# A fused attention and expert kernel: front in another order, batch 1's attention ahead of step 3, probabilities in one store

**Trace summary.** How to read it: one execution, slowest core, us unless ns; L and a number is a source line. 1 busy time by engine, 2 the same in 40 slices (tenths; PEclk the granted TensorE clock), 3 DMA queues, 4 the chain that set the end, 5 groups by cost and what they waited for, 6 DMA issues and landing times.

```text
span 91.8 us, 1499 instructions
## 1 busy us (share of the span) xinstructions
PE 86.8 (95%) x429; PEld 70.1 (76%) x429; DVE 63.8 (70%) x180; ACT 63.4 (69%) x134; POOL 64.8 (71%) x75
## 2 busy tenths in 40 slices
PE   5999999799999999999899999999999999999960
PEld 4597999688776767687788888888888888888940
DVE  0378799889997997565666956569667998664040
ACT  2465477899799999887446743598996959742210
POOL 6058655999967899999992681089996698995000
PEclk9999999999999999999999999999999999999998
DMA  1968991000199400000000004990000030000012
GB/s 24 323 192 313 420 423 38 0 0 5 33 296 386 203 0 0 0 0 7 0 0 4 0 7 161 375 368 14 0 0 7 0 114 4 0 0 0 0 42 72
DMA packets 3416, 8.80 MB, mean 96 GB/s; under 512 B 720, under 2 KB 1360, under 8 KB 3280
## 3 DMA queue, kind: packets, MB, share of 16 engines
q1 hardware_dynamic: 3120, 8.49, 25.7%
q10 hardware_dynamic: 288, 0.22, 0.8%
HBM read 8.15 MB, written 0.56 MB: 95 GB/s over the span
## 4 chain that ended last, share of the span: by engine, by line
PE 62%; POOL 14%; DMA 9%; ACT 7%; DVE 2%; issue 2%; SPq 1%; DVEq 0%; ACTq 0%
POOL hid_lo L308 8%; PE H1a L768 7%; PE H2a L768 7%; PE H2b L768 7%; PE H1b L768 7%; POOL w_lo L302 5%; DMA par_a<-params_a 4%; PE Yb L797 4%; DMA spread_b<-scratch 4%; PE Yb L799 4%; PE Yb L801 4%; PE Ya L797 3%; PE Ya L799 3%; PE Ya L801 3%; DMA scratch<-prob_t 2%
## 5 line engine op out<-in xcount | busy, mean ns | idle before, releaser
L308 POOL TENSOR_TENSOR hid_lo<-hid,hid_hi 128x512 fp32r<-128x512 f32 x31 | 39.5, 1298 | 10.4 <-ACT hid_hi L449 10.3
L449 ACT ACTIVATE hid_hi<-hid 128x512 fp32r<-128x512 f32 x32 | 19.2, 622 | 1.4 <-DVE hid L605 1.4
L302 POOL TENSOR_TENSOR w_lo<-w_raw,w_hi 128x384 fp32r<-128x384 f32 x16 | 16.1, 1016 | 2.1 <-DVE x_n L552 1.0
L598 DVE TENSOR_TENSOR glu<-silu,H2a 128x512 f32<-128x512 f32 x16 | 10.9, 683 | 7.7 <-ACT silu L443 5.1
L598 DVE TENSOR_TENSOR glu<-silu,H2b 128x512 f32<-128x512 f32 x15 | 10.2, 682 | 4.0 <-ACT silu L443 3.3
L605 DVE TENSOR_TENSOR hid<-glu,PBa 128x512 f32<-128x512 f32 x16 | 10.9, 682 | 2.8 <-POOL hid_lo L308 1.8
L443 ACT ACTIVATE silu<-H1b 128x512 f32<-128x512 f32 x15 | 8.9, 592 | 5.3 <-PE H1b L768 5.1
L443 ACT ACTIVATE silu<-H1a 128x512 f32<-128x512 f32 x16 | 9.5, 591 | 3.3 <-PE H1a L768 3.2
L605 DVE TENSOR_TENSOR hid<-glu,PBb 128x512 f32<-128x512 f32 x16 | 10.6, 682 | 0.1
L768 PE MATMUL H1a<-x_hi,w_hi 128*128 128x512 f32 (+1 forms) x17 | 7.0, 411 | 0.5 <-ACT x_hi L384 0.5
L290 POOL TENSOR_TENSOR rstd<-var_eps,minus_half 128x4 f32<-128x4 f32 (+1 forms) x4 | 3.5, 871 | 5.3 <-DVE var_eps L515 5.2
(11 more groups left out here) (218 smaller groups left out, 209.5 us busy)
## 6 DMA issues: line engine op xcount, KB each, us to landing
spread_b<-scratch SPq DMA_DIRECT2D x5, 512.0 KB, 5.1
w_raw<-weights SPq DMA_DIRECT2D x3, 768.0 KB, 6.2
spread_b<-scratch SPq DMA_DIRECT2D x1, 1024.0 KB, 7.0
w_raw<-weights SPq DMA_DIRECT2D x2, 384.0 KB, 4.0
x_in<-x SPq DMA_DIRECT2D x2, 256.0 KB, 3.6
spread_b<-scratch SPq DMA_DIRECT2D x2, 256.0 KB, 3.6
out<-x_n SPq DMA_DIRECT2D x1, 256.0 KB, 2.0
out<-x_n SPq DMA_DIRECT2D x2, 128.0 KB, 1.7
```

Of the source, the lines that this page charges most:

```text
L302: pool.tensor_tensor(out=w_lo[:, h], in0=w_raw[:, h], in1=w_hi[:, h], op=ALU.subtract).then_inc(s_wlo, 1)
L308: pool.tensor_tensor(out=hid_lo[:, s % RING], in0=hid[:, s % SHORT], in1=hid_hi[:, s % RING], op=ALU.subtract).then_inc(s_hlo, 1)
L449: act.activation(hid_hi[:, s % RING], hid[:, s % SHORT], ACT.Copy).then_inc(s_hhi, 1)
L598: dve.tensor_tensor(glu[:, s % RING], silu[:, s % SHORT], H2[bank_of(s)][:], ALU.mult).then_inc(s_glu, 1)
```

**Old kernel.**

- median of 3 runs: 93.21 us (93.06 to 94.0)
- the profiled execution's own time: 93.59 us, span in the trace 91.8 us
- granted TensorE clock: 0.997
- PE busy: 86.8 us (95%)
- DVE, ACT, POOL busy: 63.8, 63.4, 64.8 us
- PE busy by stretch: 0 to 8, 8 to 14.3, 14.3 to 20.2 us: 8.00 of 8, 6.29 of 6.3, 5.43 of 5.9 us
- 20.2 to 50, 50 to 84, 84 to 91.8 us: 29.50 of 29.8, 34.00 of 34, 4.69 of 7.8 us

**Task.**

```python
x = x + tanh(g_xattn[0]) * attention(layernorm(x), ctx, Wq, bq, Wk, bk, Wv, bv)   # one head, scale 128**-0.5
n = layernorm(x)
scores = n @ gate_w.T                                   # 8 experts
top, idx = top_k(scores, 2)
probs = one_hot(idx) weighted by softmax(top)           # 8 probabilities a token, 6 of them zero
h1, h2 = halves of einsum('btd,ehd->bteh', n, w12)      # 256 hidden each
y = sum over experts of probs * einsum('bteh,edh->bted', silu(h1) * h2, w3)
x = x + tanh(g_ffn[0]) * y
```

**Modification.**

- Front: x's columns of batch 0 are transposed and copied in two halves, the tanh of the gates comes earlier, and the copy of the centred gate weights moves from VectorE to ScalarE. Batch 1's transposes and half of its score matmuls move ahead of the first normalised transposes; the matmuls of x with the gate weights move behind the transposes of the second half, and their result is read from PSUM (the copy on ScalarE goes away). VectorE takes the score tiles 2 and 3 ahead of the values, and in batch 1 normalises the second half ahead of the first maxima.
- GpSimd splits both parts of weights 0 and 1 ahead of batch 1's variance; the power for the first half of batch 0's second norm comes ahead of batch 1's power. `HIGH_BY_POOL` is (0, 1, 6, 7) for (0, 5, 6, 7).
- Batch 1's exponential columns are copied by VectorE (`exp_columns_1`, ahead of batch 0's index search) for ScalarE, and its attention stands ahead of `up(3)` for behind it. `places` loses its last operation, which comes behind `glu_step(0)`; `gap(0)` and `probabilities(0)` come one step later.
- The probabilities go to DRAM in one store of 128 rows of 32 values for four, and the loads pick the tokens up in four pieces a row (512 bytes an expert) for one of 2048 bytes an expert; `bring` undoes the order in its read.
- `down(0)` stands behind `up(10)` for `up(9)`, and so on to step 15; from step 17 on the order is the old one. In step 6 `bring` stands behind the weights' copies. In step 13 `x2_low` stands ahead of the hidden step.

```diff
@@ -39,10 +39,12 @@
 PARTS_0 = (1, 1, 2, 4)
...
 LOW_BY_VECTOR = STEPS - 1
-HIGH_BY_POOL = (0, 5, 6, 7)
+FIRST_BROUGHT = 6
+HIGH_BY_POOL = (0, 1, 6, 7)
 HALF_COLS = [slice(0, TOK // 2), slice(TOK // 2, TOK)]
@@ -66,9 +68,9 @@
-    if s < 9:
+    if s < 10:
         return 0
-    return s - 8 if s < 16 else s - 7
+    return s - 9 if s < 16 else {16: 8}.get(s, s - 7)
@@ -153,7 +155,7 @@
         prob_t = sb("prob_t", [P, B, P // 4])
-        spread_b = sb("spread_b", [P, E, TOK])
+        spread_b = sb("spread_b", [P, 4, E * P])
         silu = sb("silu", [P, SHORT, TOK])
@@ -176,14 +178,13 @@
         ps_k, ps_a, ps_c, ps_v = H1[0], H1[1], H2[0], H2[1]
-        ps_vc, ps_g = H2[1], Y[1][:, 0:E]
-        ps_xg = H2[0][:, 0:T * E]
-        ps_x = [PB[0], Y[1]]
+        ps_vc, ps_g = H2[1], H2[0][:, 0:E]
+        ps_x = [[PB[0], PB[0], Y[1], Y[1]], [Y[1]] * T]
         ps_sim = [[PB[1], Y[0], H1[0], H1[1]], [Y[1]] * T]
...
-        ps_og = Y[0][:, 0:T * E].rearrange("p (i n) -> p i n", n=E)
+        ps_og, ps_xg = (Y[0][:, k * T * E:(k + 1) * T * E].rearrange("p (i n) -> p i n", n=E) for k in range(2))
         ps_x2 = [[PB[1], PB[1], PB[0], PB[0]], [Y[1]] * T]
@@ -251,21 +251,21 @@
                 sp.wait_ge(s_pp, b + 1)
-                for q in range(4):
-                    sp.dma_start(place.rearrange("e (i q t) -> q (e i) t", i=T, q=4)[q],
-                                 prob_t[q * P // 4:(q + 1) * P // 4, b]).then_inc(landed, 16)
-                sp.wait_ge(landed, 16 * 4)
+                sp.dma_start(place, prob_t[:, b]).then_inc(landed, 16)
+                sp.wait_ge(landed, 16)
+            def load_probs(first, n, place):
+                rows = place.rearrange("(q r) t -> q (r t)", q=4)[:, first * P:(first + n) * P]
+                return sp.dma_start(spread_b[:, :, first * P:(first + n) * P], rows.unsqueeze(0).broadcast_to([P, 4, n * P]))
...
                 e = sum(PARTS_0[:q])
-                sp.dma_start(spread_b[:, e:e + n],
-                             scratch_0[e:e + n].unsqueeze(0).broadcast_to([P, n, TOK])).then_inc(s_spread_0[q], 16)
+                load_probs(e, n, scratch_0).then_inc(s_spread_0[q], 16)
             store_probs(1, scratch, s_scratch)
...
                 sp.wait_ge(s_pb1, 2 * q + 2)
-                sp.dma_start(spread_b[:, 2 * q:2 * q + 2],
-                             scratch[2 * q:2 * q + 2].unsqueeze(0).broadcast_to([P, 2, TOK])).then_inc(s_spread[q], 16)
+                load_probs(2 * q, 2, scratch).then_inc(s_spread[q], 16)
             sp.wait_ge(s_fin, 1)
@@ -309,8 +309,9 @@
             power(0, 0, slice(0, T))
-            w_high(0)
-            w_low(0)
+            for h in range(2):
+                w_high(h)
+                w_low(h)
@@ -321,13 +322,12 @@
             pool.tensor_scalar(part_gap[:], part_gap[:], 0.25, None, ALU.mult).then_inc(s_var1, 1)
+            power(1, 2, HALF_TILES[0])
             pool.wait_ge(s_var1, 5)
...
             pool.wait_ge(s_var1, 6)
+            pool.wait_ge(s_xn, T // 2)
             pool.tensor_tensor(out=rstd[:, 1], in0=var_eps[:, 1], in1=minus_half[:], op=ALU.pow).then_inc(s_rstd, 1)
-            power(1, 2, HALF_TILES[0])
-            pool.wait_ge(s_xn, T // 2)
-            w_low(1)
             power(2, 2, HALF_TILES[1])
@@ -366,9 +366,9 @@
-            def x_columns(b):
-                act.wait_ge(s_xt, b + 1)
-                act.activation(x_col[:, b], ps_x[b][:], ACT.Copy).then_inc(s_xc, 1)
+            def x_columns(b, k, cols):
+                act.wait_ge(s_xt, k + 1)
+                act.activation(x_col[:, b, cols], ps_x[b][2 * k % T][:, cols], ACT.Copy).then_inc(s_xc, 1)
@@ -399,21 +399,25 @@
                     act.wait_ge(s_hid, 2 * g - 2)
-                act.activation(PB[g % 2][:], spread_b[:, e], ACT.Copy).then_inc(s_pb1, 1)
+                spread = spread_b[:, :, e * P:(e + 1) * P].rearrange("p q (i t) -> p i q t", i=T)
+                act.activation(PB[g % 2][:].rearrange("p (i q t) -> p i q t", i=T, q=4), spread, ACT.Copy).then_inc(s_pb1, 1)
...
             act.activation(k_col[:], ps_k[:, 0:B * J], ACT.Identity, bias=par_a[:, C_BK:C_BK + 1]).then_inc(s_k, 1)
-            x_columns(0)
+            x_columns(0, 0, HALF_COLS[0])
+            act.wait_ge(s_par_b, 16)
+            act.activation(gates[:], par_b[:, C_GX:C_GX + 2], ACT.Tanh).then_inc(s_gates, 1)
             act.wait_ge(s_aps, 1)
...
             act.activation(c_all[:].rearrange("p b j -> p (b j)"), ps_c[:, 0:B * J], ACT.Copy, scale=SCALE).then_inc(s_c, 1)
-            act.wait_ge(s_par_b, 16)
+            x_columns(0, 1, HALF_COLS[1])
+            act.wait_ge(s_gps, 1)
+            act.activation(gate_c, ps_g, ACT.Copy).then_inc(s_g, 1)
             act.wait_ge(s_vcps, 1)
             act.activation(v_col[:], ps_vc[:, 0:B * J], ACT.Identity, bias=par_b[:, C_BV:C_BV + 1]).then_inc(s_vc, 1)
-            act.activation(gates[:], par_b[:, C_GX:C_GX + 2], ACT.Tanh).then_inc(s_gates, 1)
             exps(0, 0, 1)
@@ -421,17 +425,15 @@
             exp_columns(0, 2, 2, 2)
-            x_columns(1)
-            w_high(1)
-            act.wait_ge(s_xgps, 1)
-            act.activation(xg[:].rearrange("p i e -> p (i e)"), ps_xg, ACT.Copy).then_inc(s_xg, 1)
+            x_columns(1, 2, slice(0, TOK))
             w_high(2)
+            w_high(3)
             x2_high(0, 0, HALF_COLS[0])
-            w_high(3)
             w_high(4)
+            w_high(5)
+            x2_high(0, 1, HALF_COLS[1])
             exps(1, 0, T + 1)
             exps(1, 1, T + 1)
-            x2_high(0, 1, HALF_COLS[1])
             exps(1, 2, T + 2)
@@ -448,20 +450,24 @@
-            for s in range(STEPS):
-                silu_step(s)
+            def brings(s):
                 for g in range(HALVES):
...
                         bring(g)
-                if s == 0:
+            for s in range(STEPS):
+                silu_step(s)
+                if s != FIRST_BROUGHT:
+                    brings(s)
+                if s == 1:
                     gap(0)
-                if s == 1:
-                    exp_columns(1, 3, 0, T)
                 if s < 9:
...
                     w_high(h)
+                if s == FIRST_BROUGHT:
+                    brings(s)
                 if s >= 9:
@@ -540,14 +546,18 @@
+            def exp_columns_1():
+                dve.wait_ge(s_et, 4)
+                dve.tensor_copy(e_col[:, 1], ps_e[1][0][0:J]).then_inc(s_ec1, 1)
             def scores_0():
                 dve.wait_ge(s_og, 1)
-                chain(dve.tensor_tensor(sc_part, ps_og, e_inv[:, 0].unsqueeze(2).broadcast_to([P, T, E]), ALU.mult))
-                dve.wait_ge(s_xg, 1)
-                dve.tensor_tensor(sc[:, 0], sc_part, xg[:], ALU.add).then_inc(s_sc0, 1)
+                dve.wait_ge(s_xgps, 1)
+                chain(dve.tensor_tensor(sc_part[:], ps_og, e_inv[:, 0].unsqueeze(2).broadcast_to([P, T, E]), ALU.mult))
+                dve.tensor_tensor(sc[:, 0], sc_part[:], ps_xg, ALU.add).then_inc(s_sc0, 1)
             def normalise_half(half):
-                dve.wait_ge(s_rstd, 3 + half)
+                dve.wait_ge(s_rstd, 2 + 2 * half)
                 for i in range(2 * half, 2 * half + 2):
@@ -578,6 +588,8 @@
                     note(dve.max_index(which[b][:, i], best[b][:, i], sc[:, b, i]))
+            def places_as_ones(b):
                 all_noted()
@@ -615,9 +627,6 @@
                 dve.bn_stats(stats[:, 1, i], x_in[:, 1, i]).then_inc(s_stats1, 1)
-            dve.wait_ge(s_gps, 1)
-            dve.tensor_copy(gate_c, ps_g).then_inc(s_g, 1)
             dve.wait_ge(s_c, 1)
@@ -626,14 +635,14 @@
             top_tiles(0, slice(1, 2), links[0])
+            dve.wait_ge(s_sim, 3)
+            sim_tile(0, 2)
+            dve.wait_ge(s_sim, 4)
+            sim_tile(0, 3)
             dve.wait_ge(s_gates, 1)
...
                               None, ALU.mult).then_inc(s_v, 1)
-            dve.wait_ge(s_sim, 3)
-            sim_tile(0, 2)
-            dve.wait_ge(s_sim, 4)
-            sim_tile(0, 3)
             top_tiles(0, slice(2, 3), links[0] - 1)
@@ -655,12 +664,13 @@
             x2_low(0, 0, HALF_COLS[0])
-            dve.wait_ge(s_rstd, 2)
+            dve.wait_ge(s_rstd, 3)
             dve.wait_ge(s_sim, 5)
...
             sim_tile(1, 1)
-            top_tiles(1, HALF_TILES[0], links[0])
+            first_sims = links[0]
             normalise_half(1)
+            top_tiles(1, HALF_TILES[0], first_sims)
             sim_tile(1, 2)
@@ -669,12 +679,15 @@
             best_two(0)
+            exp_columns_1()
             places(0)
...
                 if s == 0:
+                    places_as_ones(0)
+                if s == 1:
                     probabilities(0)
@@ -688,17 +701,18 @@
                     variances(B + 1, all_tiles)
+                if s == 13:
+                    x2_low(1, 2, slice(0, TOK))
                 for j in range(hid_done(s - 1) if s else 0, hid_done(s) if s < 28 else 0):
...
```

(82 more changed lines are left out.)

**Outcome.** The edit cost 4.8% of the run time.

| kernel | median us | kernel before beside it | ratio (95% interval) |
|---|---|---|---|
| changed | 98.05 (97.31 to 98.39, 4 runs) | 93.38 | 1.048 (1.040 to 1.057) |

The change made the kernel 4.8% slower, 4.67 us by the medians. The profiled execution took 98.18 us, with a span of 96.4 us.

The account below looks back on a forecast made before the run. TensorE was taken as the bound nearly everywhere, so only its idle time or waits count. The terms 0.15 + 0.5 + 0.3 - 0.4 = 0.55 us took 93.21 to 92.65 us, range 91.6 to 93.5.

Parts of the forecast that it names:

- the probabilities leave VectorE about 0.8 us later, so the brings keep their place: Loads and brings: one store saves about 1.2 us of issues, probabilities leave about 0.8 us later, so brings do not move.
- the way to the other side: First loads: 512-byte pieces costing what 2048-byte ones did land the second expert's probabilities 1.4 us late; 94.7 us; slower 0.14.
- The attention should move up by about 0.55 us.: Front: the first score sum waits for TensorE at 7.34 us, its other input is there at 6.71; attention about 0.55 us earlier.
- The glu of step 3 ends when it did.: VectorE, front: with a 0.5 us copy added, this glu still ends at 23.6 us; up(5) needs it at 24.0.
- the term of 0.15 us for the front: Front: the gain counted as kept from the earlier start, 0.15 us.
- the wait of 0.47 us: Front, TensorE: the wait for the second half's columns, 0.47 us, is filled with the moved gate matmuls.
- One more up ahead of the downs: Steps 9 to 13: GpSimd's pair takes 2.24 us, TensorE's matmuls 2.11; this pacing goes away, 4 x 0.13 = 0.5 us gained.
- the low part of x moved up: Ahead of the gate scores: moving x_lo up removes a TensorE wait of 0.28 us, counted as 0.3 us.
- the wait for the glu of step 9: At up(11): TensorE arrives at about 33.8 us, this glu ends only at 34.2; 0.4 us lost.
- One store for four saves about 1.2 us of issues: Store of the probabilities: one issue in place of four saves about 1.2 us; no term of its own in the sum.

**Why the prediction was wrong.**

**The outcome.** The forecast was 92.65 us (its terms add up to 92.66), 0.6% faster, range 91.6 to 93.5; measured were 98.05 us. The main cause is that the loads that spread the probabilities over the partitions fetch them in pieces a quarter the size, 512 bytes an expert for 2048. With the four stores and the old loads put back, and nothing else, the changed kernel took 94.84 us, 3.2 us less; with one store kept and only the loads in large pieces it took 94.35 us; and the new transfers alone in the kernel before cost 1.6 us (95.19 us for 93.56). So about half of the loss at the loads comes only together with the rest of the change. A second, smaller cause is the order behind batch 1's attention: with that put back as well, the kernel took 93.96 us, 0.75 us less than with the old transfers alone by what each is above the kernel before beside it, which is at the edge of the spread.

**The step that failed: "the probabilities leave VectorE about 0.8 us later, so the brings keep their place".** A bring is ScalarE's copy of one expert's loaded probabilities to PSUM. The sum gave the loads no term, as if they landed as fast as before. The third load (experts 2 and 3) landed 9.2 us after its issue, for 5.1, and its bring began at 35.44 us for 30.43, 2.22 us of it by waiting for that load; the probabilities left VectorE 2.8 us later, not 0.8 (1.6 us later in an execution of the kernel with one store and the old loads, whose clock was 1.00). The danger was named as the way to the other side, at 94.7 us, but put on the second expert: the first load was 0.7 us late, the second on time, the third 2.2 us late. The small pieces had been priced as one delay; in the traces it grows along the queue, from 5.5 us (the median) for loads of one expert to 9.2 for the third and 11.3 for the fourth, of two and four experts.

**"The attention should move up by about 0.55 us."** The first score sum did come 0.68 us sooner, but the attention rows also need the values, whose matmul and copy the change puts behind the first scores: they were 0.5 us later (8.56 us for 8.04), and the attention started where it had (9.25 us for 9.22). Of two inputs only the one that was shown as late had been followed.

**"The glu of step 3 ends when it did."** The glu is VectorE's product that frees the PSUM banks for a later up. That of step 3 started at 25.00 us for 23.01 in the profiled execution, in which the clock dropped, and at 23.78 us in the one with one store and the old loads, in which it did not. The copy of batch 1's exponential columns, which the change puts ahead of it on VectorE, was counted as 0.5 us and took 0.69. With 0.8 us lost there, the term of 0.15 us for the front had the wrong sign. The gate matmuls filled the wait of 0.47 us, but take 0.8 us themselves.

**The middle.** One more up ahead of the downs, and the low part of x moved up, were forecast to give 0.8 us, and the wait for the glu of step 9 to cost 0.4. In the kernel before with this part alone they gave 0.72 and cost 0.61 (0.41 of it that wait), and the time was 93.59 us beside 93.43. The mechanism was right and the cost was sized too small. In the whole change that same wait grew to 1.85 us, as the hidden steps ahead of the glu were late.

**One store for four saves about 1.2 us of issues:** right. From the first store to the first load it took 1.42 us in the changed kernel, for 2.76. But that saving came with an order in DRAM that the loads had to pick up in small pieces, and they gave back more. With one store into the old order it took 2.03 us, 0.73 us saved, and the loads stayed as fast as before.

**The clock** had no part in the forecast. It fell to 0.50 from 14.4 to 17.6 us in two of four executions; the other two still took 97.31 and 97.91 us. With the old transfers and four passes of zeros added in the front it stayed at 1.00, and the median hardly moved (94.62 us for 94.84 without the passes). It is part of the spread, not the cause.

**What to carry to other kernels.**

When a transfer is rearranged to save issues, count the pieces on its other side and follow each of the queued loads to the instruction that wants it; here one store in place of four saved 1.3 us up to the first load, and 2 MB of loads in pieces a quarter the size cost the kernel about 3 us. Try the fewer issues with the old order in memory first: here that saved 0.7 us up to the first load and cost nothing. When one input of an operation is moved up, check the other inputs in the same queue before the gain is counted. And when a copy is moved to an engine that paces the next steps, count its full time (0.69 us here) and what waits behind it: with the copy and what had been put behind it back in their places, the probabilities left 1.1 us sooner.

**What the runs showed of the hardware.**

The windows of the loads of batch 0's probabilities (stretch, length, ScalarE busy, granted clock, DMA share, GB/s), of the changed kernel and then of the kernel before:

```profile
26.00:28.00 2.00, 1.57 (x4) 1.00 0.28 69
28.00:30.00 2.00, 1.66 (x4) 1.00 0.46 120
30.00:32.00 2.00, 1.42 (x3) 1.00 0.82 255
32.00:34.00 2.00, 1.23 (x3) 1.00 0.91 314
```

```profile
24.00:26.00 2.00, 2.00 (x6) 1.00 0.50 99
26.00:28.00 2.00, 1.85 (x4) 1.00 1.09 364
28.00:30.00 2.00, 2.00 (x6) 1.00 1.01 389
```

The changed kernel's first two loads have pieces of 512 bytes, the third of 1024 and the fourth of 2048; before they have 2048, 2048, 4096 and 8192. From 26 to 30 us of the changed kernel the DMA engines moved 69 to 120 GB/s and were busy only 0.28 to 0.46 of the time: they were mostly not at work, rather than working slowly. Behind that came 255 to 314 GB/s, and before, 364 to 389. Windows of half a microsecond show that the slow stretch has an end that the size of the piece alone does not explain: 42 to 89 GB/s from 26.5 to 29.0 us, then 242 to 289 from 29.5 to 30.5, while ScalarE was still waiting for the first load. With the new transfers alone in the kernel before, it is 39 to 85 GB/s from 23.5 to 26.0 us and 264 to 323 from 26.5 to 27.5, again from about 4 us behind the first load's issue on. What sets the pace of the small pieces, ahead of the engines or in DRAM, no run here shows.

The Trainium skill, "DMA: Bandwidth & Descriptors", section "Specifications", gives 512 bytes as the least transfer for line rate. This case's traces do not agree that pieces of 512 bytes get the full rate, for broadcast loads (two loads of 256 KB landed after 5.5 us, the median, for 3.6 us), and the measurement decides.

TensorE's clock fell to 1.2 GHz in a stretch in which it was nearly always busy, after short idle times (0.17 us of 1 at 7 to 8 us, 0.11 at 9 to 10, 0.67 in all from 4 to 14), and in only some executions of the same kernel: of the 29 executions of kernels with the changed front and no passes added, 6 had a mean clock of 0.976 to 0.981, and of 46 with the front of before none was under 0.992. In the kernel with one store and the old loads a drop cost 0.9 to 1.4 us (95.37 and 95.39 us, for 93.97 to 94.51). The Trainium skill, "TensorE: Matmul & The Clock Gate", Part 1, says that the clock is set by how busy the engine has been. These counts agree with it, and so do the four executions with the idle times filled, all at 1.00, though four are too few to show it by themselves.
